# Mamba block on eight cores: input rows queued first, four convolution buffers in the first chunk, decays computed four ahead

### What does this kernel compute?

```python
# x: (8, 2048, 1024) f32; W_in (1024, 4096), W_x (2048, 1056), W_dt (1024, 2048), W_out (2048, 1024)
def mamba(x):
    x, z = split(x @ W_in, 2)                    # 2048 channels each
    x = silu(conv1d_depthwise(x, conv_w, 4 taps, causal) + conv_b)
    dt_in, B, C = split(x @ W_x, [1024, 1040])   # 16 states
    dt = softplus(dt_in @ W_dt + b_dt)
    A = -exp(A_log)
    h[t] = exp(dt[t] * A) * h[t-1] + dt[t] * B[t] * x[t]      # per channel and state
    y = sum_s(h * C) + x
    return (y * silu(z)) @ W_out
def ffn(x):                                      # one of 8 experts
    idx = argmax(log_softmax(logits) - log(-log(u)))
    return x @ W[idx] + b[idx]
x = x + layernorm(mamba(layernorm(x)))
out = x + layernorm(ffn(layernorm(x)))
```

### Which lines change?

The arithmetic of the reference stays as it is.

- SyncE queues the four blocks of input rows before all constants, the fourth into `da` instead of a reused `fb`; GpSimd starts the weights when the third block has landed. The conv constants have a semaphore of their own; the expert's choice is worked out after the convolutions.
- In chunk 0 convolution j uses raw buffer and accumulator j % 4, and those with j % 4 == 1 run on GpSimd.
- In the W_x stage of chunk 0 one broadcast of C (`crep`) goes with each block instead of two; eight move into the first states.
- The z-projections and gates of chunk 0 go at two per five states, over 37 states, instead of one per two states.
- `da` has four buffers. W_x has two buffers and, in chunk 0, four more in `weff`, and the W_x blocks of later chunks are spaced five states apart instead of three; their loads follow that spacing.

```diff
-NWX = 3
+NWX = 2
+NDA = 4
...
-        da = sb("da", [128, 3 * CH], F32)
+        da = sb("da", [128, NDA * CH], F32)
...
         def tail_norm(c):
+        z_time = {5 * (j // 2) + 1 + j % 2: j for j in range(16)}
+        crep_time = {s: 8 + i for i, s in enumerate((4, 5, 8, 10, 12, 13, 14, 15))}
...
+        def conv_slots(c, j):
...
+            if c > 0:
+                return craw, cacc[:, (j % 2) * CH:(j % 2 + 1) * CH]
+            return ((craw, dtt, fb, xr)[j % 4],
+                    (cacc[:, 0:CH], cacc[:, CH:2 * CH], mb[:, 0:CH], mb[:, CH:2 * CH])[j % 4])
...
+        def on_pool(c, j):
...
+            return c > 0 or j % 4 == 1
...
+        def wx_of(c, d):
...
+            if c == 0 and 2 <= d < 6:
+                return weff[:, (d - 2) * 2048:(d - 1) * 2048], d
+            return wxr[:, (d % NWX) * 2048:(d % NWX + 1) * 2048], d % NWX
...
+        def wx_before(c, d):
...
+            if c == 0:
+                return (0, d - 6) if d >= 6 else None
+            return (c, d - NWX) if d >= NWX else (c - 1, 8 - NWX + d)
...
         def sync_program(e):
-            for dst, src in ((pa[:, 0:256], da_log2), (wcol[:], dconv_wt), (cbcol[:], dconv_b2), (bdtcol[:], db_dt2),
-                             (rowid, drowid), (kid, dkid), (lgu[:, 0:8], dlogits), (lgu[:, 8:16], du1)):
+            for r in range(4):
+                e.dma_start(out=ln_src(0, r)[:, 0:D], in_=dx[r * 128:(r + 1) * 128, :]).then_inc(
+                    ld_x0[r].sem, ld_x0[r].up(r))
+            for dst, src in ((wcol[:], dconv_wt), (cbcol[:], dconv_b2)):
+                e.dma_start(out=dst, in_=src).then_inc(ld_cw.sem, ld_cw.up("all"))
+            for dst, src in ((pa[:, 0:256], da_log2), (bdtcol[:], db_dt2), (rowid, drowid), (kid, dkid),
+                             (lgu[:, 0:8], dlogits), (lgu[:, 8:16], du1)):
...
-            for r in range(4):
-                if r == 3:
-                    e.wait_ge(v_ln.sem, v_ln.of("norm", 0, 0))
-                e.dma_start(out=(fb, mb, xr, fb)[r][:, 0:D], in_=dx[r * 128:(r + 1) * 128, :]).then_inc(
-                    ld_x0[r % 3].sem, ld_x0[r % 3].up(r))
...
         def pool_wx(e, c, d):
-            n = c * 8 + d
-            p = n % NWX
-            if n >= NWX:
-                e.wait_ge(pe_g.sem, pe_g.of("xp", *divmod(n - NWX, 8)))
-            e.dma_start(out=wxr[:, p * 2048:(p + 1) * 2048], in_=dw_x[:, d, :]).then_inc(
-                ld_wx[p].sem, ld_wx[p].up(c, d))
+            dst, p = wx_of(c, d)
+            if wx_before(c, d):
+                e.wait_ge(pe_g.sem, pe_g.of("xp", *wx_before(c, d)))
+            e.dma_start(out=dst, in_=dw_x[:, d, :]).then_inc(ld_wx[p].sem, ld_wx[p].up(c, d))
...
         def pool_conv(e, c, j):
-            a = cacc[:, (j % 2) * CH:(j % 2 + 1) * CH]
+            raw, a = conv_slots(c, j)
...
-            e.wait_ge(ac_silu.sem, ac_silu.of(*divmod(n - 2, NT)))
-            e.tensor_scalar(a, craw[:, 0:CH], wcol[:, j * 4:j * 4 + 1], 1.0, ALU.mult, ALU.mult).then_inc(
+            if c > 0:
+                e.wait_ge(ac_silu.sem, ac_silu.of(*divmod(n - 2, NT)))
+            elif j == 1:
+                e.wait_ge(ld_cw.sem, ld_cw.of("all"))
+                e.wait_ge(pe_g.sem, pe_g.of("ht", 0, 2, 1))
+            e.tensor_scalar(a, raw[:, 0:CH], wcol[:, j * 4:j * 4 + 1], 1.0, ALU.mult, ALU.mult).then_inc(
...
-                e.tensor_scalar(t, craw[:, k:k + CH], wcol[:, j * 4 + k:j * 4 + k + 1], 1.0, ALU.mult,
+                e.tensor_scalar(t, raw[:, k:k + CH], wcol[:, j * 4 + k:j * 4 + k + 1], 1.0, ALU.mult,
...
-            if c == 0 and it < 2 and s % 2 == 1 and it * 8 + s // 2 + 2 < 16:
-                pool_win(e, 0, 2 * (it * 8 + s // 2 + 2) + 1)
+            if g - 1 in z_time and z_time[g - 1] + 2 < 16:
+                pool_win(e, 0, 2 * (z_time[g - 1] + 2) + 1)
...
-                if it in (9, 10, 11) and s == 0:
+                if it in (9, 10) and s == 0:
...
-                if it == 12 and s in (9, 12, 15):
-                    pool_wx(e, c + 1, 3 + (s - 9) // 3)
-                if it == 13 and s in (5, 8):
-                    pool_wx(e, c + 1, 6 + (s - 5) // 3)
+                o = (it - 12) * 16 + s - 9
+                if o >= 0 and o % 5 == 0 and o // 5 + 2 < 8:
+                    pool_wx(e, c + 1, o // 5 + 2)
...
+                if c == 0 and (it, s) == (10, 5):
+                    pool_brep(e)
...
         def pool_program(e):
+            e.wait_ge(ld_x0[2].sem, ld_x0[2].of(2))
...
-            for d in range(NWX):
+            for d in range(6):
...
-            e.wait_ge(v_set.sem, v_set.of("offs"))
-            e.indirect_dma_start(brep[:, 0:D], None, dffn_b,
-                                 bass.IndirectOffsetOnAxis(ap=offs[:, 8:9], axis=0)).then_inc(
-                                     ld_fb.sem, ld_fb.up("b"))
+            for j in range(1, 16, 4):
+                pool_conv(e, 0, j)
...
-                if s % 2 == 0 and NWX <= s // 2 + 2 < 8:
-                    pool_wx(e, 0, s // 2 + 2)
+                if s in (4, 8):
+                    pool_wx(e, 0, 5 + s // 4)
...
-            if c == 0 and it < 2 and s % 2 == 1:
-                pe_xz(e, 0, 2 * (it * 8 + s // 2) + 1)
+            if g in z_time:
+                pe_xz(e, 0, 2 * z_time[g] + 1)
+            if g in crep_time:
+                pe_crep(e, 0, crep_time[g])
...
-                if it == 12 and s in (7, 8, 10, 11, 13, 14):
-                    pe_xp(e, c + 1, (s - 7) // 3, (s - 7) % 3)
-                if it == 13 and s in (3, 4, 6, 7, 9, 10, 12, 13):
-                    pe_xp(e, c + 1, 3 + (s - 3) // 3, (s - 3) % 3)
-                if it == 14 and s in (2, 3):
-                    pe_xp(e, c + 1, 7, s - 2)
-                if it == 14 and s in (5, 6, 7, 8):
-                    pe_bc(e, c + 1, s - 5)
+                for h in range(2):
+                    o = (it - 12) * 16 + s - 7 - h
+                    if o >= 0 and o % 5 == 0 and o // 5 < 8:
+                        pe_xp(e, c + 1, o // 5, h)
+                if it == 14 and s in (3, 4, 7, 8):
+                    pe_bc(e, c + 1, (3, 4, 7, 8).index(s))
...
-                pe_crep(e, 0, 2 * d)
-                pe_crep(e, 0, 2 * d + 1)
+                pe_crep(e, 0, d)
+                if d == 2:
+                    pe_mask(e)
...
+            raw = conv_slots(c, j)[0]
...
-            if n > 0:
+            if c > 0:
...
-            e.copy(craw[:, 0:3], tails[:, j * 3:j * 3 + 3]).then_inc(ac_silu.sem, ac_silu.up("halo", c, j))
-            e.copy(craw[:, 3:3 + CH], ps[:, 0:CH])
+            elif j >= 4:
+                conv_done(e, 0, j - 4)
+            e.copy(raw[:, 0:3], tails[:, j * 3:j * 3 + 3]).then_inc(ac_silu.sem, ac_silu.up("halo", c, j))
+            e.copy(raw[:, 3:3 + CH], ps[:, 0:CH])
...
-            b = (j % 2) * CH
-            e.activation(uslot(c, j), cacc[:, b:b + CH], AF.Silu, bias=cbcol[:, j:j + 1]).then_inc(
+            e.activation(uslot(c, j), conv_slots(c, j)[1], AF.Silu, bias=cbcol[:, j:j + 1]).then_inc(
...
         def ac_decay(e, g):
-            if g >= 3:
-                e.wait_ge(v_ss.sem, v_ss.of("scan", g - 3))
+            if g >= NDA:
+                e.wait_ge(v_ss.sem, v_ss.of("scan", g - NDA))
...
-            b = (g % 3) * CH
+            b = (g % NDA) * CH
...
-            if c == 0 and it < 2 and s in (4, 8, 12):
-                for j in (it * 8 + s // 2 - 2, it * 8 + s // 2 - 1):
-                    ac_z(e, 0, j)
-            if c == 0 and it in (1, 2) and s == 1:
-                ac_z(e, 0, it * 8 - 2)
-                ac_z(e, 0, it * 8 - 1)
+            if g < 40 and g % 5 == 4:
+                ac_z(e, 0, g // 5 * 2)
+                ac_z(e, 0, g // 5 * 2 + 1)
+            if g - 1 in crep_time:
+                ac_crep(e, 0, crep_time[g - 1])
...
-                for pos, d in (((12, 10), 0), ((12, 13), 1), ((13, 0), 2), ((13, 6), 3), ((13, 9), 4), ((13, 12), 5),
-                               ((13, 15), 6), ((14, 5), 7)):
-                    if (it, s) == pos:
-                        ac_xp(e, c + 1, d)
+                o = (it - 12) * 16 + s - 10
+                if o >= 0 and o % 5 == 0 and o // 5 < 8:
+                    ac_xp(e, c + 1, o // 5)
...
         def scalar_program(e):
+            for r in range(2):
+                ac_rstd(e, v_ln, (0, r), r * 16)
+            for r in range(2):
+                ac_ht(e, 0, r, 0)
+                ac_ht(e, 0, r, 1)
+                ac_rstd(e, v_ln, (0, r + 2), r * 16)
+            for r in range(2, 4):
+                ac_ht(e, 0, r, 0)
+                ac_ht(e, 0, r, 1)
+            e.wait_ge(ld_cw.sem, ld_cw.of("all"))
+            for j in range(20):
+                if j >= 4:
+                    ac_u(e, 0, j - 4)
+                if j < 16:
+                    ac_raw(e, 0, j)
+            ac_bc(e, 0)
...
-            ac_rstd(e, v_ln, (0, 0), 0)
-            ac_rstd(e, v_ln, (0, 1), 16)
-            e.wait_ge(pe_g.sem, pe_g.of("mask"))
```

(88 more changed lines are left out.)

### What does the profiler show before the change?

One profiled execution on the slowest core, in us unless ns is written; L12 is line 12 of the kernel. 1 busy time (PEld: TensorE's weight loads), 2 busy tenths in 40 slices (PEclk: granted clock), 3 DMA queues, 4 the chain that ended last, 5 costly groups with the idle time before them and its releaser, 6 DMA issues.

```text
span 1997.9 us, 34458 instructions; the slowest of 8 cores (1989.2 to 1997.9 us)
## 1 busy us (share of the span) xinstructions
PE 1424.0 (71%) x9057; PEld 736.2 (37%) x9057; DVE 1717.9 (86%) x1631; ACT 1319.9 (66%) x2337; POOL 1014.3 (51%) x855
## 2 busy tenths in 40 slices
PE   1666667776876777777876777777977667667665
PEld 1233333333444433334443433334443333333322
DVE  2615798888899999999999999999999999999933
ACT  1336868888767777777777777777766666556512
POOL 2032248888455767778355767777341432432002
PEclk9888889999888888898988898888978788787678
DMA  9144545566543443354623443454602211111021
GB/s 171 21 53 63 113 73 86 87 93 112 99 74 57 66 76 59 63 88 76 110 48 56 67 75 59 69 87 70 93 17 43 56 36 38 32 41 30 17 66 64
DMA packets 103629, 134.97 MB, mean 68 GB/s; under 512 B 41620, under 2 KB 66452, under 8 KB 103444
## 3 DMA queue, kind: packets, MB, share of 16 engines
q0 software_dynamic: 34992, 73.84, 28.1%
q1 hardware_dynamic: 68452, 58.93, 10.6%
HBM read 181.40 MB, written 25.17 MB: 103 GB/s over the span
## 4 chain that ended last, share of the span: by engine, by line
DVE 31%; PE 22%; ACT 18%; issue 18%; POOL 6%; DMA 3%; DVEq 1%; ACTq 1%; SPq 0%; POOLq 0%
DVE hl L1194 20%; ACT da L971 7%; PE psX L708 5%; PE psG L637 5%; DVE hm L1206 4%; PE psG L624 4%; PE psY L724 3%; DVE st L1140 3%; ACT L971 2%; DVE cacc L1176 2%; DVE ygs L1215 2%; PE psG L664 1%; POOL cacc L452 1%; PE psG L691 1%; PE psG L677 1%
## 5 line engine op out<-in xcount | busy, mean ns | idle before, releaser
L971 ACT ACTIVATE da<-dtt,pa 128x512 f32<-128x512 f32 x1024 | 723.0, 720 | 430.4 <-DVE hl L1194 428.0
L1194 DVE TENSOR_TENSOR_SCAN hl<-da,hcol,psX 128x512 bf16<-128x512 f32 x768 | 927.0, 1260 | 40.2 <-ACT da L971 20.8
L708 PE MATMUL psX<-diagB,wT 128*128 128x128 bf16 x4096 | 452.3, 241 | 417.2 <-DVE hl L1194 397.9
L708 PEld LDWEIGHTS psX<-diagB,wT 128*128 128x128 bf16 x4096 | 312.5, 107 | 701.4 <-issue 625.3
L724 PE MATMUL psY<-hm,ident_sb 128*128 128x512 bf16 x1024 | 454.5, 445 | 2.8 <-DVE hl L1194 2.8
L1194 DVE TENSOR_TENSOR_SCAN hl<-da,psX 128x512 bf16<-128x512 f32 x256 | 293.9, 1201 | 106.2 <-PE psX L708 66.2
L1206 DVE TENSOR_TENSOR hm<-hl,crep 128x2048 bf16<-128x2048 bf16 x256 | 345.9, 1351 | 0.2 <-DVE hl L1194 0.2
L430 POOL TENSOR_TENSOR dtt<-dtt,sp 128x512 f32<-128x512 f32 x64 | 82.2, 1285 | 339.5 <-ACT sp L960 322.7
L624 PE MATMUL psG<-hT,win 128*128 128x512 bf16 x896 | 237.0, 412 | 15.8 <-DMA win<-w_in 9.1
L452 POOL TENSOR_TENSOR cacc<-cacc,lnb 128x512 f32<-128x512 f32 x144 | 206.7, 1435 | 21.4
L449 POOL TENSOR_SCALAR lnb<-craw,wcol 128x512 f32<-128x512 f32 x144 | 132.7, 922 | 24.7 <-POOL cacc L452 16.7
(11 more groups left out here) (118 smaller groups left out, 1681.7 us busy)
## 6 DMA issues: line engine op xcount, KB each, us to landing
win<-w_in POOLq DMA_DIRECT2D x112, 256.0 KB, 7.3
wxr<-w_x POOLq DMA_DIRECT2D x32, 512.0 KB
wdt<-w_dt POOLq DMA_DIRECT2D x64, 256.0 KB, 6.5
xr<-x SPq DMA_DIRECT2D x21, 512.0 KB, 7.5
d_sz<-zst SPq DMA_DIRECT2D x64, 128.0 KB, 2.9
szl<-d_sz SPq DMA_DIRECT2D x64, 128.0 KB, 3.5
d_yg<-ygs SPq DMA_DIRECT2D x64, 128.0 KB, 2.5
ygl<-d_yg SPq DMA_DIRECT2D x14, 512.0 KB, 6.3
```

What stands on the lines that cost most here:

```text
L708: mm = e.matmul(psX[g % NX][:, q * 128:(q + 1) * 128], wT[:, p * CH + q * 128:p * CH + (q + 1) * 128], diagB[:, s * CH + q * 128:s * CH + ...
L971: e.activation(da[:, b:b + CH], dtt[:, p * CH:(p + 1) * CH], AF.Exp, scale=pa[:, it * 16 + s:it * 16 + s + 1]).then_inc(ac_da.sem, ac_da.u ...
L1194: e.tensor_tensor_scan(hl[:, q * CH:(q + 1) * CH], da[:, b:b + CH], psX[g % NX][:, 0:CH], init, ALU.mult, ALU.add).then_inc(v_ss.sem, v_ss ...
```

### What were the times without the change?

| | |
|---|---|
| median of three runs | 2001.93 us |
| the profiled execution's own time | 1999.41 us |
| its span, slowest core | 1997.9 us (all cores 1989.2 to 1997.9) |
| busy: TensorE, VectorE, ScalarE, GpSimd | 71%, 86%, 66%, 51% of the span |
| granted TensorE clock, mean of a core | 0.85 to 0.86 of full speed |
| first scan starts | 164.01 us |
| W_x stage: first matmul of two successive blocks | 143.92 and 148.36 us |
| bytes moved, 0 to 20, 20 to 40, 40 to 60 us | 144, 203, 131 GB/s |
| VectorE busy in 300 to 400 us | 86.86 us |
| VectorE busy in 1000 to 1600 us | 575.29 us |

### Did it help?

The edit saved 3.1% of the run time.

The changed kernel takes 1941.03 us against 2001.32 us (medians of four), ratio 0.9692 (95% interval 0.9673 to 0.9712): about 60 us less. The forecast was 1935 with a range of 1917 to 1956. In some executions the cores of one die, or of both, had a lower granted clock and took longer: here 1966.6 us with 0.78 to 0.79 on cores 0 to 3, against 1937.6 to 1941.5 us for the other three.

A forecast was written before the change was run, and what follows sets the result against it. VectorE, 86% busy, was taken to set the pace in the scans and to have no scan to run in the opening. Savings of 21 + 17 + 4 + 25 = 67 us from 2001.9 gave 1935 us, range 1917 to 1956.

The forecast's parts named there:

- The early start: Opening: four row blocks first, weights held back; first projection starts near 23 instead of 44.50, saving 21 us.
- the 4 us of delay: Opening: first weights and conv constants somewhat delay the first projection, after rows near 13 and 5.7 us more.
- The convolutions: First chunk's 16 convolutions: four raw buffers instead of one, GpSimd pacing each group of four; 52 us, 17 us saved.
- three rounds of 11 us: Convolutions: GpSimd's one takes about 9 us with gaps, 11 with gate and copy before the next; three such rounds.
- 19 us for start and end: Convolutions: 19 us of start and end, added to the three rounds to make 52 us.
- The W_x stage: W_x stage of the opening: one broadcast fewer per block lets three banks overlap the copy; 4 us saved.
- The scans: Scans: a decay one further ahead removes most short decay waits and shrinks the long ones; 25 us saved.
- The strongest way to slower: W_x loads of chunks 1 to 3: two buffers make all 24 late, 3 us each, 72 us, giving 2007; slower 0.03.

### Why was the prediction right, and where its steps were not?

The kernel fell from 2001 to 1941 us for two reasons: its first scan starts 44.3 us sooner (119.7 us instead of 164.0, means of the cores), because the input rows are loaded first with no constant awaited ahead of them and the 16 convolutions no longer go through one raw buffer, and its 1024 scans take 21.2 us less (1716.4 instead of 1737.6), because the decays are computed four scans ahead. The forecast of 1935 us summed 21 + 17 + 4 us in the opening and 25 in the scans; measured were 26.3 + 12.2 + 4.5, 1.3 us of the first dt that was not forecast, and 21.2 in the scans less 1.0 for a longer tail. That the sum came so near is in part luck: the start gave 5 us more than forecast, the convolutions 5 us less and the scans 4 us less. Three of its steps did not go as told.

**The early start (21 forecast, 26.3 measured): the rows were the cause, the hold only a small part of it, and one term was too large.** The prediction took the late landing of the input rows, the fourth block's above all, as what delays the first projection; in the old kernel each norm did begin only when its block had landed, the fourth at 38.95 us. As the cure it took the rows first in their queue and the weights held back. It foresaw the rows by 13 us, 5.7 us from there to the first projection, and some 4 us of delay by the first weights and constants. The rows were in by 11.5 us and the projection started at 18.5 (means of the cores), released on every core by ScalarE's copy of the normed rows: the 4 us of delay did not come. The hold itself gave little. With it removed from the changed kernel, the rows were in by 16.4 us, the first projection started at 22.8 us (18.5 with it, 44.8 before), and the total was 1937.6 us: 4.3 us there and nothing that the total shows.

What the prediction did not see is a second condition. With the rows first in the queue of the old kernel alone, they landed within 17 us, yet the first projection came at 54.8 us, 10 us later than before: the last constants landed at 38.7 us, and the engines' programs waited for them before the norms. In the changed kernel without the hold the last constants were as late (37.9 us as a mean of the cores), and the first projection started at 22.8, because their readers, with the choice of the expert, stand behind the norms and convolutions. So the early start needs both: the rows ahead of the constants, and the wait for the constants behind the norms. The prediction mentions "some delay" of the constants and missed that their place decides the sign. The Trainium skill, "DMA: Bandwidth & Descriptors", section "Queues, rings and completion order", says that each DMA engine takes turns between its queues packet by packet. The trace agrees: from 18 to 32 us of the kernel with the rows first alone, 608 packets of the constants' queue passed beside 608 of the weights' queue, the ones 0.08 MB together and the others 2.22 MB. Behind the rows stood 932 packets of 1 KB or less; few bytes, but each waited for its turn.

**The convolutions (17 forecast, 12.2 measured): the term was mis-sized, because a cost was left out.** The prediction let GpSimd, with one convolution in four, set the pace in three rounds of 11 us, and added 19 us for start and end. The rounds came as told, 10.3, 11.0 and 11.0 us (GpSimd's convolutions started at 25.70, 35.95, 46.94 and 57.98 us on the slowest core); start and end took 24.9 us (7.1 before the first, 17.9 from the last on), because VectorE's share, for which the sum has no term, ends last. While GpSimd convolves, VectorE's multiply-adds take 983 to 1040 ns instead of 752, its multiplies up to 1035 instead of 481; twelve convolutions cost it 47.2 us instead of 12 x 2.74 = 32.9. In this piece of the changed kernel's timeline the same multiply takes 1.48 us beside GpSimd's sum and 0.48 between two of GpSimd's convolutions:

```profile
40.93 1.51 POOL L480 TENSOR_TENSOR cacc<-cacc,lnb 128x512 f32<-128x512 f32 x1
41.25 1.48 DVE L1209 TENSOR_SCALAR mb<-fb,wcol 128x512 f32<-128x512 f32 x1
...
46.29 0.48 DVE L1209 TENSOR_SCALAR mb<-xr,wcol 128x512 f32<-128x512 f32 x1
...
46.94 1.24 POOL L473 TENSOR_SCALAR cacc<-dtt,wcol 128x512 f32<-128x512 f32 x1 [1.98 <-ACT tails L921]
```

With all sixteen on VectorE the operations were back at 752 and 481 ns and the stage took 53.6 us instead of 57.1: the four buffers give the whole gain, and GpSimd's quarter costs 3.5 us. The Trainium skill, "GPSIMD Engine Reference", section "1. Specifications", states that GpSimd shares its SBUF interfaces with VectorE, with contention for VectorE's instructions that have two SBUF inputs or run in a two-port mode. The trace agrees for the two kinds that it can tell apart: the multiply-adds stretch (two SBUF inputs), while the scans, one input of which is in PSUM, take 1244 ns in the mean beside a GpSimd operation and 1246 without one. That the plain multiplies stretch too would need the two-port mode; no run here shows which mode they ran in.

The multiply of the states by C (two SBUF inputs) is the dearest case, in both kernels. It takes 1199 ns in the mean where no GpSimd operation runs beside it, but where GpSimd makes eight diagonals in a row it ends only with the last of them, here in the changed kernel (8.18 us in the old one):

```profile
546.36 8.07 POOL L442 TENSOR_TENSOR diagB<-ident_sb,bct 128x512 bf16<-128x512 bf16 x8
547.36 8.15 DVE L1243 TENSOR_TENSOR hm<-hl,crep 128x2048 bf16<-128x2048 bf16 x1
```

Two multiplies per core are held up so, 7.9 and 8.15 us, about 14 us that the change left untouched.

**The W_x stage (4 forecast, 4.5 measured): true there, and given back.** Eight broadcasts of C moved out of it into the first states, where VectorE then waited 10.6 us for them. With all sixteen back in the opening the first scan came 6.2 us later, but the first 40 states took 68.0 us instead of 77.3: the move costs 3 us at state 40, and it is why the first 40 states show no gain (77.5 before, 77.3 after). In the old kernel four decays and the new handling of W_x alone bring them from 77.5 to 72.6 us. The 4.6 us from there to 68.0 go with the gates over 37 states and all else that the two kernels differ in; the gates' share was not tried alone.

**The scans (25 forecast, 21.2 measured): cause right, the give-back unforeseen.** VectorE's waits for decays fell by 51 us (62.4 to 11.2, means of the cores). Given back were the 10.6 us for the broadcasts, 10.1 more for ScalarE's copies of the expert's output (7.0 to 17.1), 11 of slower multiplies by C and 4 for the scans' inputs from TensorE. With three decay buffers again the kernel took 1969.4 us, the multiplies were as fast as before and the copies back at 6.6 us (means of cores 4 to 7); with four decays and the W_x handling alone the old kernel took 1979.8 us, 23.8 us less in the scans, with slow multiplies and 16.8 us for the copies. So the slower multiplies and the longer copy waits come with the fourth buffer and not with the new opening; why is open. The wider spacing of W_x and of the gates gave the scans little without the fourth buffer: with three they took 1742.2 us, 10 us of it for the broadcasts, against 1737.6 before.

**The strongest way to slower** that the prediction named, late W_x loads with two buffers instead of three, 3 us for each of 24, did not come. The 48 states of each chunk that hold that stage took 81.6, 83.4 and 77.0 us against 82.1, 84.5 and 77.3 (means of the cores), and the W_x matmuls waited 1 us for a load, on all eight cores together.

What stays open: whether the first projection 4.3 us later, without the hold, costs anything in the total, which moves by as much from one execution to the next. It was not tried whether the constants' wait alone, moved behind the norms without the rows first, would help; the trace of the old kernel speaks against it, as its constants were in at 17.3 us, and its norms began at 21.9, 26.4, 31.5 and 38.95 us, each when its rows had landed.

### What carries over to other kernels?

Before a transfer is moved to the front, follow what it pushes back: a program in fixed order that waits for a small constant ahead of the big data is as late as that constant. Constants that are small in bytes can be many in packets, and beside a stream of weights each packet waits its turn. A part given to GpSimd is priced with what it does to VectorE's two-input operations at the same time, and where VectorE has to end last anyway, more buffers alone can be the better half of such a change. One buffer more ahead of the engine that sets the pace removed here most of its short waits (51 of 62 us), but only a part came back as time (21 us), and work moved out of a serial opening must not be awaited in the first steps behind it.

### What did the runs show of the hardware?

- A constant of eight numbers queued at 7.88 us behind 2 MB of rows landed at 38.7 us, beside about 7 MB of weights on the other queue; queued ahead of the rows, at 4.42 us, the same constant was there by 17.3. From 18 to 32 us, 608 packets of the constants (0.08 MB) passed beside 608 packets of weights (2.22 MB).
- VectorE's f32 multiply of 128x512 took 0.48 us alone and up to 1.48 us beside GpSimd's f32 sum; GpSimd's sum took 1.26 or 1.51 us in that stretch.
- VectorE's bf16 multiply of 128x2048 took 1.20 us alone and 8.15 us beside eight GpSimd multiplies in a row (8.07 us together): it ended with the last of them. Scans with one input in PSUM took 1244 ns beside GpSimd operations and 1246 without.
